# First and second batch's steps placed among the preparation, context loaded in pieces

**Profiler page.** The page is one execution under the profiler, slowest core; times in us unless marked ns, Lnnn a source line. Parts: engine busy times, 40 slices in busy tenths (PEclk is TensorE's granted clock), DMA queues, the critical chain, the costliest instruction groups (busy, mean ns, idle before and its releaser), DMA issues.

```text
span 1452.5 us, 24205 instructions
## 1 busy us (share of the span) xinstructions
PE 1331.5 (92%) x9044; PEld 1005.5 (69%) x9044; DVE 1157.8 (80%) x2212; ACT 519.7 (36%) x932; POOL 90.9 (6%) x105
## 2 busy tenths in 40 slices
PE   4899877799999999999999999999999999999897
PEld 3556655567686867777777777777777777767665
DVE  3579766979898888888898888898989797989551
ACT  2433312243434343433334334343434343343231
POOL 0000000010101000010101010101010101010100
PEclk8799988999999999999999999999999999999978
DMA  6347720000101010101010101010101010100000
GB/s 196 72 168 155 195 85 8 15 12 18 22 4 35 0 39 0 39 0 39 0 39 0 39 0 39 0 39 0 37 2 28 11 28 11 28 11 15 11 8 8
DMA packets 93901, 52.83 MB, mean 36 GB/s; under 512 B 64657, under 2 KB 88513, under 8 KB 93618
## 3 DMA queue, kind: packets, MB, share of 16 engines
q1 hardware_dynamic: 89778, 49.25, 13.8%
q10 hardware_dynamic: 4096, 3.22, 0.7%
HBM read 32.28 MB, written 20.18 MB: 36 GB/s over the span
## 4 chain that ended last, share of the span: by engine, by line
PE 74%; DVE 10%; issue 7%; ACT 4%; DMA 2%; SPq 2%; POOL 0%; DVEq 0%; ACTq 0%; POOLq 0%
PE psB L815 42%; PE psA L815 22%; PE psB L818 10%; ACT AR L604 3%; DVE AR L1459 2%; DVE sm L1450 2%; DVE nm L1439 1%; PE psA L818 1%; DVE xb L1463 1%; DMA scr_k<-AR 1%; DMA scr_v<-xb 1%; DVE AR L1441 0%; DMA bk<-in_L_xattn_bk 0%; DVE AR L1587 0%; DMA scr_dn<-wcon 0%
## 5 line engine op out<-in xcount | busy, mean ns | idle before, releaser
L604 ACT ACTIVATE AR<-psB 77x512 f32<-77x512 f32 (+1 forms) x288 | 160.6, 590 | 208.1 <-PE psB L818 174.6
L818 PE MATMUL psB<-ident,AR 128*77 128x128 f32 (+1 forms) x1216 | 180.5, 288 | 38.2 <-ACT AR L604 17.8
L818 PEld LDWEIGHTS psB<-ident,AR 128*77 128x77 f32 (+1 forms) x1216 | 135.8, 149 | 94.1 <-ACT AR L604 43.7
L815 PE MATMUL psB<-wo,AR 128*128 128x256 f32 x640 | 153.3, 392 | 2.5 <-ACT AR L604 0.7
L729 ACT ACTIVATE AR<-AR 128x1232 f32<-128x1232 f32 x64 | 78.8, 1231 | 168.1 <-DVE AR L1441 166.5
L815 PEld LDWEIGHTS psB<-wo,AR 128*128 128x128 f32 x640 | 120.5, 194 | 24.7 <-ACT AR L604 6.3
L815 PE MATMUL psB<-AR,wexp 128*128 128x256 f32 x512 | 123.0, 386 | 0.7 <-ACT AR L604 0.7
L815 PE MATMUL psB<-wcon,AR 128*128 128x256 f32 x512 | 117.3, 382 | 0.9 <-ACT AR L794 0.9
L815 PE MATMUL psA<-xT_b,wq 128*128 128x256 f32 x512 | 113.2, 379 | 1.3 <-ACT xT_b L776 1.3
L1587 DVE SCALAR_TENSOR_TENSOR AR<-psA,bq,rope 128x256 f32<-128x256 f32 x256 | 104.6, 475 | 7.6 <-PE psA L815 5.8
L815 PEld LDWEIGHTS psB<-AR,wexp 128*128 128x128 f32 x512 | 97.0, 194 | 18.0 <-ACT AR L604 1.1
(11 more groups left out here) (162 smaller groups left out, 1937.5 us busy)
## 6 DMA issues: line engine op xcount, KB each, us to landing
scr_k<-AR SPq DMA_DIRECT2D x24, 308.0 KB, 2.9
v<-scr_v SPq DMA_DIRECT2D x16, 308.0 KB
kr<-scr_k SPq DMA_DIRECT2D x16, 308.0 KB, 3.7
xa<-in_x SPq DMA_DIRECT2D x16, 256.0 KB, 2.9
out<-XB SPq DMA_DIRECT2D x16, 256.0 KB, 2.2
scr_v<-v SPq DMA_DIRECT2D x12, 256.0 KB, 3.4
kp<-scr_k SPq DMA_DIRECT2D x16, 154.0 KB, 3.5
scr_v<-xb SPq DMA_DIRECT2D x6, 256.0 KB, 2.9
```

Source lines behind the costliest of these rows:

```text
L604: nc.scalar.activation(dst, src, ACT.Copy).then_inc(s, 1)
L815: return nc.tensor.matmul(out_, lhsT, rhs, start=start, stop=stop, skip_group_check=True)
L818: return nc.tensor.transpose(out_, in_, ident[0:rows, 0:rows])
```

**Starting point.**

- the profiled execution's own time: 1454.3 us
- its span: 1452.5 us
- granted TensorE clock, mean: 0.967
- PE busy: 1331.5 us (92%)
- DVE busy: 1157.8 us (80%)
- ACT busy: 519.7 us (36%)
- POOL busy: 90.9 us (6%)
- moved by DMA: 52.83 MB, mean 36 GB/s
- the chain that ended last: PE 74%, DVE 10%, issue 7%, ACT 4%, DMA 2%

**Computes.**

```python
x = x + tanh(g_xattn[0]) * L0_xattn(layernorm(x), ctx, ctx, W_q, W_k, W_v, W_o, mask)   # 16 heads of 16
x = x + tanh(g_ffn[0])   * L0_ffn(layernorm(x), w_gate, w_up, w_down)                   # fp4_linear, width 704
x = x + tanh(g_xattn[1]) * L1_xattn(layernorm(x), ctx, ctx, lengths, ln_g, ln_b, Wq, bq, ..., bo)  # 16 heads of 64, rope
x = x + tanh(g_ffn[1])   * L1_ffn(layernorm(x), W_exp, b_exp, up_weights, up_bias, down_weights, W_con, ...)

def fp4_linear(x, w):            # both sides rounded to FP4 in blocks of 16
    return einsum('bsk,nk->bsn', fp4_quant_dequant(x), fp4_quant_dequant(w))

def L1_ffn(x, ...):              # butterfly: 10 stages of 2x2 mixes over 1024
    h = butterfly(x @ W_exp + b_exp, up_weights, 1024)
    h = gelu(h + up_bias)
    return butterfly(h, down_weights, 1024) @ W_con + b_con + down_bias
```

**Patch.** The context is loaded in five pieces and a tail, behind the first batch's tokens, each piece with a semaphore of its own (the last piece and the tail have one each); the transposes kT and the statistics kv_st wait for one piece at a time, and k0 for as many tiles as its columns need. A name in a BEGIN list may carry a batch, as a_T@1, and the steps may be any of turns 0 to 2, so that one part of the lists holds the preparation, all of the first batch's a_ steps, most of the second's, and most of the first batch's b_ steps. Three turns are written out ahead of the loop, which then covers 3 to 15. The order of the preparation itself is also another one on every engine.

```diff
@@ -329,10 +330,13 @@
         for name in BEGIN_PE.split():
             if name == "a_s0":
                 E["scores"] = at
+            if name == "a_s0@1":
+                E["scores1"] = at
             if name in USES:
                 E[name] = at
                 at += USES[name]
         E["end"] = at
+        E.setdefault("scores1", at)
         assert [n for n in BEGIN_ACT.split() if n in USES] == [n for n in BEGIN_PE.split() if n in USES]
...
         def ring_turns(n, r):
@@ -351,25 +355,28 @@
             order = [(n, int(o)) for n, o in (entry.split(":") for entry in order.split())]
             assert sorted(n for n, _ in order) == sorted(step)
-            last = 2
-            first = [n for n in begin.split() if n not in prepare]
-            assert set(first) <= set(step) and set(prepare) <= set(begin.split())
-            for name in begin.split():
-                if name in prepare:
-                    prepare[name]()
+            last = 3
+            words = [(n, int(k or 0)) for n, _, k in (word.partition("@") for word in begin.split())]
+            first = [(n, k) for n, k in words if n not in prepare]
+            assert {n for n, _ in first} <= set(step) and set(prepare) <= {n for n, _ in words}
+            offset = dict(order)
+            assert all(k < last - offset[n] for n, k in first)
+            for n, k in words:
+                if n in prepare:
+                    prepare[n]()
                 else:
-                    step[name](0)
+                    step[n](k)
             def written_out(i):
-                for name, o in order:
-                    if 0 <= i - o < B and not (name in first and i == o):
-                        step[name](i - o)
+                for n, o in order:
+                    if 0 <= i - o < B and (n, i - o) not in first:
+                        step[n](i - o)
             for i in range(last):
                 written_out(i)
             with eng.Fori(last, B) as i:
-                for name, o in order:
-                    step[name](i - o if o else i)
+                for n, o in order:
+                    step[n](i - o if o else i)
             for i in range(B, B + last):
                 written_out(i)
...
@@ -378,10 +385,13 @@
         def _(sp):
             def loads():
                 sp.dma_start(ident[:, :], ident_c).then_inc(ld_id, 16)
+                sp.dma_start(xa[:, :, :], x[0].rearrange("(t p) d -> p t d", p=P)).then_inc(xa_in, 16)
                 flat = ctxt.rearrange("b k d -> (b k) d")
-                sp.dma_start(ctx_n[:, 0:NT - 1, :], flat[0:(NT - 1) * P].rearrange("(n p) d -> p n d", p=P)).then_inc(ld_ctx, 16)
-                sp.dma_start(ctx_n[0:RT, NT - 1, :], flat[(NT - 1) * P:B * K]).then_inc(ld_ctx, 16)
-                sp.dma_start(xa[:, :, :], x[0].rearrange("(t p) d -> p t d", p=P)).then_inc(xa_in, 16)
+                for n in range(4):
+                    sp.dma_start(ctx_n[:, 2 * n:2 * n + 2, :], flat[2 * n * P:(2 * n + 2) * P].rearrange("(n p) d -> p n d", p=P)
+                                 ).then_inc(ld_ctx[n], 16)
+                sp.dma_start(ctx_n[:, NT - 2, :], flat[(NT - 2) * P:(NT - 1) * P]).then_inc(ld_ctx[4], 16)
+                sp.dma_start(ctx_n[0:RT, NT - 1, :], flat[(NT - 1) * P:B * K]).then_inc(ld_tail, 16)
                 for dst, src in ((wk0, w_k0), (wv0, w_v0)):
                     sp.dma_start(dst[:, :, :], src.rearrange("(c p) n -> p c n", p=P)).then_inc(ld_kv0, 16)
...
@@ -822,11 +832,17 @@
                     pe.wait_ge(pre_ev, u - 3)
                 if u == E["scores"]:
                     pe.wait_ge(a.sub, T)
+                if u == E["scores1"]:
+                    pe.wait_ge(a.sub, 2 * T)
                 return Sc[u % 4]
-            def tiles(src, e):
+            def tiles(src, e, loading):
                 for n in range(5):
                     bank = turn(E[e] + n)
+                    if loading:
+                        pe.wait_ge(ld_ctx[n], 16)
+                    if loading and n == 4:
+                        pe.wait_ge(ld_tail, 16)
                     for c in range(C):
                         for h in range(2):
                             rows = rows_of(2 * n + h)
@@ -835,14 +851,13 @@
             def kT():
                 pe.wait_ge(ld_id, 16)
-                pe.wait_ge(ld_ctx, 32)
-                tiles(ctx_n, "kT")
+                tiles(ctx_n, "kT", True)
             def k0():
                 pe.wait_ge(ld_kv0, 32)
-                pe.wait_ge(pre_ev, E["kT"] + 5)
                 for n in range(8):
                     m, q = n // 4, n % 4
+                    pe.wait_ge(pre_ev, E["kT"] + (KB * K * (q + 1) + 2 * P - 1) // (2 * P))
                     bank = turn(E["k0"] + n)
                     for c in range(C):
                         last = mm(bank[:, 0:KB * K], wk0[:, c, m * P:(m + 1) * P], cT_raw[:, c, KB * K * q:KB * K * (q + 1)], c == 0, c == C - 1)
@@ -859,7 +874,7 @@
             def kN():
                 pe.wait_ge(kv_n, 1)
-                tiles(ctx_n, "kN")
+                tiles(ctx_n, "kN", False)
...
             def up_T():
+                pe.wait_ge(ld_id, 16)
...
@@ -1022,7 +1038,7 @@
                         pe.wait_ge(a.qT, i + 1)
                         pe.wait_ge(a.k_in, 16 * i + 16)
                         if isinstance(i, int) and i < 2:
-                            pe.wait_ge(pre_ev, (E["scores"], E["end"])[i])
+                            pe.wait_ge(pre_ev, (E["scores"], E["scores1"])[i])
                             pe.wait_ge(c_mask, 3)
...
@@ -1296,8 +1312,11 @@
                 pre.sync()
             def kv_st():
-                dve.wait_ge(ld_ctx, 32)
                 for t in range(NT):
+                    if t % 2 == 0:
+                        dve.wait_ge(ld_ctx[t // 2], 16)
+                    if t == NT - 1:
+                        dve.wait_ge(ld_tail, 16)
...
 BEGIN_PE = (
-    "kT a_T k0 v0 bc kN a_q uT v1_0 v1_1 v1_2 k1_0 v1_3 a_s0 k1_1 a_s1 k1_2 g k1_3 uA k1_4 v1_4 uB a_pt0 v1_5 k1_5 "
-    "dC k1_6 v1_6 k1_7 v1_7 k1_8 a_pt1 v1_8 k1_9 a_o u a_y0 a_y1 uC k1_10 k1_11 dB v1_9 k1_12 a_fT d k1_13 a_gu0 "
-    "k1_14 a_gu1 k1_15 a_gu2 dA bvo a_gu3")
+    "kT k0 v0 kN bc k1_0 v1_0 a_T v1_1 k1_1 uT v1_2 a_q g v1_3 a_s0 k1_2 a_s1 k1_3 k1_4 dC k1_5 a_pt0 uA a_pt1 v1_4 "
+    "a_o k1_6 a_y0 a_y1 uB u k1_7 v1_5 k1_8 v1_6 k1_9 dB a_fT k1_10 a_gu0 uC a_gu1 v1_7 k1_11 v1_8 a_gu2 k1_12 d "
+    "a_gu3 dA k1_13 v1_9 a_T@1 k1_14 a_q@1 a_hT0 a_s0@1 a_d0 k1_15 a_s1@1 a_hT1 bvo a_d1 a_pt0@1 b_T b_q0 a_pt1@1 "
+    "b_q1 b_q2 a_o@1 b_q3 a_y0@1 a_y1@1 b_s0 a_fT@1 a_gu0@1 a_gu1@1 b_s1 a_gu2@1 b_pt0 a_gu3@1 b_pt1 b_pt2 b_pt3 "
+    "b_o0 b_pt4 b_pt5 b_o1 b_pt6")
...
 BEGIN_DVE = (
-    "a_st rk init a_nm kv_st kv_nm fp4_g bf_build k1_0 a_s0 k1_1 a_s1 k1_2 k1_3 a_m0 a_n0 k1_4 fp4_u k1_5 a_m1 "
-    "a_n1 k1_6 k1_7 bf_second k1_8 fp4_d k1_9 a_y0 a_y1 k1_10 a_fst k1_11 a_fnm a_fe a_fr k1_12 k1_13 a_gu0 k1_14 "
-    "a_gu1 k1_15 a_gu2 bvo ready a_gu3")
+    "a_st init kv_st kv_nm rk fp4_g a_nm k1_0 bf_build k1_1 a_s0 k1_2 a_m0 k1_3 a_s1 a_n0 k1_4 a_m1 k1_5 a_n1 fp4_u "
+    "a_y0 k1_6 a_y1 bf_second a_fst k1_7 a_fnm k1_8 a_fe a_fr k1_9 a_st@1 k1_10 a_nm@1 a_gu0 fp4_d a_gu1 k1_11 a_hq0 "
+    "a_gu2 a_he0 k1_12 a_gu3 a_hr0 a_hq1 k1_13 a_he1 k1_14 a_hr1 a_s0@1 a_d0 k1_15 a_s1@1 a_m0@1 bvo a_n0@1 a_d1 "
+    "b_st b_nm a_m1@1 a_n1@1 b_q0 b_r0 b_q1 b_q2 b_r1 b_r2 b_q3 a_y0@1 a_y1@1 a_fst@1 b_r3 a_fnm@1 a_fe@1 a_fr@1 "
+    "ready b_s0 a_gu0@1 b_m0 b_n0 a_gu1@1 a_hq0@1 b_s1 a_gu2@1 b_m1 b_n1 a_he0@1")
...
 BEGIN_SP = (
-    "loads k0_0 k0_1 k0_2 k0_3 k0_4 loads2 v1_0 k0_5 v1_1 k0_6 k0_7 a_k v1_2 k1_0 k1_1 v0o v1_3 k1_2 k1_3 k1_4 "
-    "loads3 v1_4 v1_5 v1_6 k1_5 a_v up v1_7 k1_6 v1_8 dn k1_7 k1_8 k1_9 row v1_9 k1_10 k1_11 w1q lno k1_12 b_v k1_13 "
-    "k1_14 k1_15 b_k")
+    "loads k0_0 k0_1 k0_2 k0_3 k0_4 loads2 v0o a_x k0_5 v1_0 k0_6 a_v v1_1 k0_7 v1_2 a_k loads3 k1_0 k1_1 a_k@1 k1_2 "
+    "k1_3 k1_4 k1_5 dn v1_3 up lno k1_6 a_x@1 k1_7 v1_4 v1_5 k1_8 k1_9 v1_6 v1_7 k1_10 a_v@1 row k1_11 k1_12 v1_8 "
+    "v1_9 w1q k1_13 k1_14 k1_15 b_v b_k")
...
```

More of the change, by code:

```diff
@@ L311, in flamingo_kernel @@
         scores4 = psA[:, :, 0:QH * K].rearrange("p r (h k) -> p r h k", k=K)
-        ld_id, ld_const, ld_gate, ld_ctx, ld_kv0, ld_w0, ld_kn, ld_kv1 = (
-            sem(n) for n in ("ld_id", "ld_const", "ld_gate", "ld_ctx", "ld_kv0", "ld_w0", "ld_kn", "ld_kv1"))
+        ld_id, ld_const, ld_gate, ld_tail, ld_kv0, ld_w0, ld_kn, ld_kv1 = (
+            sem(n) for n in ("ld_id", "ld_const", "ld_gate", "ld_tail", "ld_kv0", "ld_w0", "ld_kn", "ld_kv1"))
         ld_g, ld_u, ld_d, ld_w1, ld_wq1, ld_stage, ld_wcon, ld_wexp = (
@@ L318, in flamingo_kernel @@
         dn_out, dn_in, up_out, up_in, row_out, row_in = (sem(n) for n in ("dn_out", "dn_in", "up_out", "up_in", "row_out", "row_in"))
+        ld_ctx = [sem(f"ld_ctx{n}") for n in range(5)]
         xa_in, y_out = sem("xa_in"), sem("y_out")
@@ L1643 @@
 BEGIN_PE = (
```

(16 more changed lines are left out.)

**Predicted.** The prediction took PE to bound the kernel where it is full, with 62.5 us idle in the first 300 us. Gains of 9, 14 and 6 us summed to 29, giving likeliest 1424 us, range 1407 to 1443.

**After the run.** Faster: a run takes 2.3% less time than it did.

The changed kernel took 1418.05 us (median of 4 runs, 1416.37 to 1423.51) against 1452.91 us before: ratio 0.9769, 95% interval 0.9743 to 0.9796, so 34.9 us or 2.3% faster. The profiled execution took 1418.09 us with a span of 1416.3 us.

What follows compares the result with a forecast made beforehand.

Steps and rivals of the forecast that it cites:

- a sum of 29 us: First 300 us: gain 9 at the start, plus 14 of idle time and 6 of low clock in 200:300.
- That PE is idle 62.5 us in the first 300 us, and that the loop is full: PE idle 24.8 us in 0:80, 9.2 in 80:200, 28.5 in 200:300; in 400:1200 busy 771.6 of 800 us.
- The start, 9 us: At the start, k0 and v0 fill the 8.1 us xn_a wait; the 12.3 us context wait shortens by about 4.
- The stretch 200:300, 14 us of idle time and 6 us of clock: In 200:300, a little over half of 25 us idle above the loop's rate filled; 6 of 10 us low clock regained.
- I leave 80:200 as it is.: In 80:200, where PE was idle 9.2 us and DVE busy 92 of 120 us, no gain was counted.
- The way to the other side: Ahead of the loop, two stalls of some 20 us cancel the gain, about 1462 us; chance of slower 0.09.
- The written-out turn, nearly nothing: Ahead of the loop, the written-out turn costs or saves nearly nothing.

**Why the prediction was right, and where it was not.**

The forecast was 1424 us by a sum of 29 us; the kernel took 1418.05 us, 34.9 us less than before. **The main cause is overlap:** the second batch's first steps now fill PE (TensorE's matmuls) and DVE (VectorE) while the last pieces of the preparation wait on each other. With the placed steps taken out of the changed kernel, batch 2 (the third batch, whose first transposes both kernels pass) began at 280.74 us instead of 260.96, 19.8 us later, and the kernel took 1444.66 us; with the same steps in the same order but behind the preparation batch 2 began at 287.34 us and the kernel took 1445.05 us. Two executions of the same preparation were 3.0 us apart at batch 2 (263.99 and 260.96 us), so the 19.8 us are good to some 3 us, and where a forecast below is met within 1 us, part of that is luck.

**That PE is idle 62.5 us in the first 300 us, and that the loop is full.** Right as the place to look. From batch 2 to the last transposes of xn_a (a batch's normalised tokens) both kernels take 1023.34 us; up to batch 2 PE's idle time fell from 62.5 to 39.5 us.

**The start, 9 us: the 8.1 us wait for xn_a filled, the wait for the context shortened.** The size was right: bc's block, the first long one of the butterfly weights, begins 9.8 us earlier, and with only the start changed, batch 2 began 9.1 us earlier (281.59 against 290.71 us) and the kernel took 1443.07 us against 1451.85. The reason was half wrong. I gave about 4 us to the smaller first piece of the context, and PE's waits for the context did fall from 12.3 to 9.6 us; with the context in one transfer in the changed kernel, batch 2 began only 0.6 us later (261.58 us), which is within the 3 us. The pieces start the first transposes 5.9 us earlier, but bc waits for the butterfly weights in either case and begins at 39.34 us with one transfer and at 38.90 with pieces; with pieces its 16 matmuls then ran at a granted clock of 0.50 in 12.28 us, with one transfer at 0.68 in 9.14 us. The gain is the order: k0 and v0, the first attention's keys and values, stand where PE waited 8.1 us for xn_a. That wait hung on a load of constants: in the chain of waits of the kernel before, bk's transfer runs from 14.07 to 20.88 us, VectorE's step rk waits for it, and a_nm, which makes xn_a, stood behind rk.

**The stretch 200:300, 14 us of idle time and 6 us of clock.** The total was right: from bc's block to batch 2 the changed kernel takes 222.06 and not 242.01 us, 19.95 us less, of which 12.5 are PE's idle time and 7.4 its busy time, and the placement alone brought 19.8 us. Up to batch 2, between the kernel with the placement taken out and the changed one, PE's idle time fell from 50.9 to 39.5 us and its busy time from 229.9 to 221.4 us, so 11.4 us came from idle time and 8.4 from busy time, for the same work at a mean granted clock of 0.93 and not 0.90. Part of this is one wait that the kernel without the placement has and the changed one has not: bvo, the last piece of the preparation, came early enough in it to wait 3.1 us for its weights, and then its 16 matmuls took 6.31 us and not 3.69; before the change they took 3.62 us. The Trainium skill, "TensorE: Matmul & The Clock Gate", section "What's actually happening", says that the clock is set by how busy PE has been recently. The traces here agree in so far as the slow stretches begin behind waits, as bvo's does; but bc's block of the changed kernel, behind a wait of 3.87 us, stayed at a granted clock of 0.50 from 38.90 to 51.11 us although PE was busy all of that time.

**"I leave 80:200 as it is."** This step failed. PE's idle time in that stretch did fall by only 1.0 us (9.2 to 8.2), but the stretch is where the overlap happens. The prediction saw that the first steps went between the k1 and v1 pieces (the second attention's keys and values), but looked for the filling behind them. From 80 us to bvo the changed kernel needs 115.1 us and the one without the placement 108.3; in these 6.8 us more DVE does 17.4 us more work (103.2 against 85.8 us busy) and PE 9.7 us more (106.9 against 97.2). DVE is then 90% busy in that stretch, above the loop's 87%. Behind bvo the way to batch 2 is 62.2 and not 86.1 us. The Trainium skill, "Perfetto Trace Analysis", section "Optimization Strategy", names this: where the most-contended engine changes over time, it can pay to interleave the regimes. The runs agree, with 19.8 us: without the placement PE is the busier engine up to bvo (97.2 against DVE's 85.8 of 108.3 us) and DVE behind it (69.9 against PE's 60.1 of 86.1 us).

**The way to the other side, stalls of b_s0 (the second attention's scores) on the last k1 stores and their load back, or on DVE.** Stalls of that size did not come. PE waited 2.84 us ahead of b_s0, and for DVE's rotation, not for a transfer. The 1462 us named for it were also added up wrong: two stalls of 20 us on top of 1424 us give 1464.

**The written-out turn, nearly nothing.** Right: with three turns alone the kernel before took 1449.28 us (ratio 0.9984, 0.9964 to 1.0003), and the changed kernel with two turns took 1418.33 us.

**What the sum did not have: 6.4 us at the end.** Behind the last transposes of xn_a the kernel before takes 138.4 us and the changed one 132.0, with the same code, and some 58 matmuls there ran at a granted clock of 0.50 in the one and 0.86 in the other. Four kernels with the placed steps in their lists took 132 us, four without took 138. No run shows a path from the change to it: moving the steps behind the preparation kept the short end (131.9 us) though it kept none of the gain ahead of it, and that kernel's span was 1442.6 us against 1442.0 of the one with the steps taken out and an end of 137.8 us. The times of the runs that were not traced suggest that one kernel can end either way: of nine runs with the placement taken out, six took 1443.8 to 1447.0 us at mean clocks of 0.967 to 0.970, the traced one with its long end among them, and three took 1437.2 to 1438.2 us at 0.974 and 0.975, a gap of the size of these 6 us. No trace of the three shows it. The cause of these 6.4 us stays open. They are the difference between the 29.75 us at batch 2, which the sum of 29 us met, and the 36.2 us between the two profiled spans.

**What to carry to other kernels.**

Where a preparation on all engines precedes a pipelined loop and leaves engines waiting, try the loop's first steps among the last pieces of the preparation, not behind them: the order of the steps alone was worth nothing here, their overlap 20 us of 1453. Read the gain of such a change at places that both kernels pass (here batch 2's first transposes): they told the 29.75 us of the change from 6.4 us at the end that the change is not known to cause. Even such a place moved by 3.0 us between two executions of the same preparation, so differences below that say nothing; whole runs of one kernel lay up to 14 us apart. And before splitting a load so that an engine can start early, look for the next load that it will wait for: 5.9 us of earlier start became 0.6 us.

**What the runs showed of the hardware that was not expected.**

The time of the kernel before ranged from 1446.44 to 1455.62 us over 25 runs in one job, with mean granted clocks of 0.976 in the shortest and 0.967 in the longest: executions of the same code differ by several microseconds, and the shorter ones go with the higher clock. And about 58 matmuls that come shortly behind a wait of 2.91 us in either kernel ran at a clock of 0.50 before and 0.86 in the changed kernel; from the last transposes of xn_a to the end it took 132 us in the traces of four kernels and 138 us in those of four others.

A granted clock of 0.50 also lasted through work without a gap: bc's block behind a wait of 3.87 us ran at 0.50 from 38.90 to 51.11 us in the changed kernel with PE busy in all of it, and the 59 matmuls near the end of the kernel before ran 13.5 us so. With one transfer for the context the wait ahead of bc's block was 1.96 us and the same 16 matmuls took 9.14 us at 0.68.
